# The mixer's Fourier transform: 49 rows of 64 tokens with twiddle constants in place of a 64 by 49 residue factoring over two periods

## The edit

The transform is factored with token = 64 * a + j (49 rows a of 64 tokens j). The first forward transform runs over the 49 rows (25 frequencies kept, real and imaginary, for two images: 100 columns in place of 132 for each channel), the second over the 64 positions, with another matrix for each of the 25 frequencies; the twiddles stand in these matrices. The inverse mirrors this. So 3.2 MB of matrices are loaded at the start of the rounds (two transfers of 128 rows). The buffer of two periods goes: the layernorm writes one buffer ordered by j and then a, the copies, the zeroing and the scattering copy go, and the residual is one VectorE operation per tile straight from PSUM, which also replaces GpSimd's second addition. For each round TensorE's matmuls become: input product 128 (before 98), first forward 192 with 50 columns (192 with 66), second forward 50 with 128 columns (66 with 98), output product 100 with 64 rows out (66 with 98), first inverse 192 with 25 rows out and 64 columns, in four groups of output rows (192 with 33 and 49, in two), last inverse 128 on half of the rows in each (98). The gates run in 13 tiles of up to 256 columns in place of 14 of up to 245.

```diff
-N1, N2 = 64, 49
-K1 = N1 // 2 + 1
+NA, NJ = 49, 64
+K1 = NA // 2 + 1
+NQ = 2 * K1
+CA = CH // NJ
...
-H_T = [(s, min(5, N2 - s)) for s in range(0, N2, 5)]
-A_T = [(s, min(7, MH - s)) for s in range(0, MH, 7)]
-X_T = [(s, min(5, K1 - s)) for s in range(0, K1, 5)]
-T_T = [(s, min(10, K1 - s)) for s in range(0, K1, 10)]
-Z_T = [(s, min(10, C - s)) for s in range(0, C, 10)]
-Y_T = [(s, min(7, N2 - s)) for s in range(0, N2, 7)]
-NX, NT, NZ = len(X_T), len(T_T), len(Z_T)
+def tiles_of(total, size):
+    return [(s, min(size, total - s)) for s in range(0, total, size)]
+
+
+H_T = tiles_of(NJ, 5)
+A_T = tiles_of(MH, 10)
+X_T = tiles_of(NQ, 4)
+T_T = tiles_of(NQ, 8)
+Z_T = tiles_of(C, 8)
+Y_T = tiles_of(NJ, 10)
+NX, NT, NZ, NY = len(X_T), len(T_T), len(Z_T), len(Y_T)
+X1 = 7
...
+BESIDE_LN = [[("t", n) for n in T_LATE[:1]], [("t", n) for n in T_LATE[1:]]] + [[("z", n)] for n in range(NZ)] + [[]]
...
-            ring = sb("two_periods", [128, 2 * N], at=part)
-            hm = sb("mixer_in", [128, MH, N2], at=part)
-            fa = sb("dft1", [128, 2 * K1, MH], at=part)
-            g = sb("gated", [MH, GR, X_T[0][1], 2, N2], at=part)
-            tr = sb("gate_t", [MH, TR, 2, 5 * N2], at=part)
-            ur = sb("gate_u", [MH, TR, 2, 5 * N2], at=part)
-            tm = sb("mixer_out", [2 * N2, 2, K1, C], at=part)
-            z = sb("idft2", [128, 2, N2, C], at=part)
+            ln = sb("mixer_tokens", [128, NJ, NA], at=part)
+            hm = sb("mixer_in", [128, MH, NJ], at=part)
+            fa = sb("dft1", [128, NQ, MH], at=part)
+            g = sb("gated", [MH, GR, 4, 2, NJ], at=part)
+            tr = sb("gate_t", [MH, TR, 2, 4 * NJ], at=part)
+            ur = sb("gate_u", [MH, TR, 2, 4 * NJ], at=part)
+            tm = sb("mixer_out", [128, C, NQ], at=part)
+            z = sb("idft2", [128, NJ, C], at=part)
+            f2 = sb("forward_twiddles", [128, K1, 2 * NJ], at=part)
+            i2 = sb("inverse_twiddles", [128, NJ, NA], at=part)
+            s_tw = sem("twiddles_loaded")
...
+            side += [("y", n, c2_s, n, "mid", 5) for n in range(NY) if n % 3 == 2]
...
+            mid += [("y", n, c2_s, n, "mid", n % 3) for n in range(NY) if n % 3 < 2]
...
+                sp.dma_start(f2[:, :, :].rearrange("p k j -> p (k j)"), twiddles[:, 0:TW_F2]).then_inc(s_tw, 16)
+                sp.dma_start(i2[:, :, :].rearrange("p k j -> p (k j)"), twiddles[:, TW_F2:TW_F2 + TW_I2])\
+                    .then_inc(s_tw, 16)
...
-                        for k in range(NCH - 2):
-                            pool.wait_ge(ln_s["A"].sem, ln_s["A"].done(f, k))
-                            pool.nop(nofuse=True)
-                            nc.gpsimd.tensor_copy(ring[:, N + k * CH:N + (k + 1) * CH], ring[:, k * CH:(k + 1) * CH])\
-                                .then_inc(dup_s.sem, 1)
-                    if m is not None:
-
-                        if f is not None:
-                            pool.wait_ge(h_ps.sem, h_ps.done(f))
-                        else:
-                            pool.wait_ge(c2_s.sem, c2_s.done(m - 1))
-                        pool.nop(nofuse=True)
-                        nc.gpsimd.memset(ring[:, :], 0.0).then_inc(hole_s.sem, 1)
-
-                        for k in range(NCH):
-                            tok = slice(k * CH, (k + 1) * CH)
-                            pool.wait_ge(c1_s.sem, c1_s.done(m, k))
-                            nc.gpsimd.tensor_tensor(xb[:, tok], xb[:, tok], ring[:, N + k * CH:N + (k + 1) * CH], ALU.add)\
-                                .then_inc(c2_s.sem, 1)
-
-
-                for buf in (xmi, fa, z, ring, hm):
-                    nc.gpsimd.memset(buf.ap(), 0.0).then_inc(s_init3, 1)
-                pool.wait_ge(s_init3, 5)
+
+
+                nc.gpsimd.memset(xmi[:, :, :], 0.0).then_inc(s_init3, 1)
...
-                    nc.scalar.copy(tm[:, n // NT, s:s + cnt, :].rearrange("p k c -> p (k c)"),
-                                   bank_of["t", n][0:2 * N2, 0:cnt * C]).then_inc(t_s.sem, 1)
+                    nc.scalar.copy(tm[:, :, s:s + cnt],
+                                   bank_of["t", n][:, 0:cnt * C].rearrange("p (k c) -> p c k", c=C)).then_inc(t_s.sem, 1)
...
-                        for k in range(NCH - 2, NCH):
-                            act.wait_ge(ln_s["A"].sem, ln_s["A"].done(f, k))
-                            nc.scalar.copy(ring[:, N + k * CH:N + (k + 1) * CH], ring[:, k * CH:(k + 1) * CH])\
-                                .then_inc(dup2_s.sem, 1)
...
-                        act.wait_ge(hole_s.sem, hole_s.done(m))
-                        for n, (s, cnt) in enumerate(Y_T):
-
-                            act.wait_ge(y_ps.sem, y_ps.done(m, n))
-                            ra = ring[:, :]
-                            dst = bass.AP(ra.tensor, ra.offset + N1 * s, [ra.ap[0], [N1, cnt], [N2, N1]])
-                            nc.scalar.copy(dst, bank_of["y", n][:, 0:cnt * N1].rearrange("p (a b) -> p a b", b=N1))\
-                                .then_inc(y_s.sem, 1)
...
-                        at = N1 * (s + r)
                         for b in range(2):
-                            ins = mm(bank_of["h", n][64 * b:64 * b + N1, r * MH:(r + 1) * MH],
-                                     ring[:, at:at + N2 * (N1 - 1) + 1:N2], wa1[:, b, :])
+                            ins = mm(bank_of["h", n][64 * b:64 * b + NA, r * MH:(r + 1) * MH], ln[:, s + r, :],
+                                     wa1[:, b, :])
                     ins.then_inc(h_ps.sem, 1)
 
                 def dft1(f, n):
 
                     s, cnt = A_T[n]
+                    rows = slice(0, 64 + NA)
                     free("a", n)
                     for r in range(cnt):
                         for ri in range(2):
-                            ins = mm(bank_of["a", n][64 * ri:64 * ri + N2, r * 2 * K1:(r + 1) * 2 * K1],
-                                     hm[:, s + r, :], c("f1")[:, ri * 2 * K1:(ri + 1) * 2 * K1])
+                            ins = mm(bank_of["a", n][64 * ri:64 * ri + NJ, r * NQ:(r + 1) * NQ],
+                                     hm[rows, s + r, :], c("f1", rows)[:, ri * NQ:(ri + 1) * NQ])
                     ins.then_inc(a_ps.sem, 1)
 
                 def dft2(m, n):
 
-                    b, (s, cnt) = n // NX, X_T[n % NX]
-                    rows = slice(0, 64 + N2)
+                    s, cnt = X_T[n]
                     free("x", n)
                     for r in range(cnt):
-                        ins = mm(bank_of["x", n][0:MH, r * 2 * N2:(r + 1) * 2 * N2],
-                                 fa[rows, K1 * b + s + r, :], c("f2", rows))
+                        ins = mm(bank_of["x", n][0:MH, r * 2 * NJ:(r + 1) * 2 * NJ],
+                                 fa[:, s + r, :], f2[:, (s + r) % K1, :])
                     ins.then_inc(x_ps.sem, 1)
 
                 def mixer_out(m, n):
 
-                    b, (s, cnt) = n // NT, T_T[n % NT]
+                    s, cnt = T_T[n]
                     free("t", n)
-                    pe.wait_ge(g_s.sem, g_s.done(m, 2 * (NX * b + (s + cnt - 1) // 5) + 1))
+                    pe.wait_ge(g_s.sem, g_s.done(m, 2 * T_LAST[n] + 1))
                     for r in range(cnt):
-                        tile, row = divmod(s + r, 5)
-                        ins = mm(bank_of["t", n][0:2 * N2, r * C:(r + 1) * C],
-                                 g[:, (NX * b + tile) % GR, row, :, :].rearrange("p r f -> p (r f)"), wa2[0:MH, :])
+                        tile, row = divmod(s + r, 4)
+                        for ri in range(2):
+                            ins = mm(bank_of["t", n][64 * ri:64 * ri + NJ, r * C:(r + 1) * C],
+                                     g[:, tile % GR, row, ri, :], wa2[0:MH, :])
                     ins.then_inc(t_ps.sem, 1)
 
                 def idft2(m, n):
 
-                    b, (s, cnt) = n // NZ, Z_T[n % NZ]
-                    pe.wait_ge(t_s.sem, t_s.done(m, NT * b + NT - 1))
+                    s, cnt = Z_T[n]
+                    pe.wait_ge(t_s.sem, t_s.done(m))
                     free("z", n)
                     for r in range(cnt):
-                        for ri in range(2):
-                            ins = mm(bank_of["z", n][64 * ri:64 * ri + K1, r * N2:(r + 1) * N2],
-                                     tm[:, b, :, s + r], c("i1", slice(0, 2 * N2))[:, ri * N2:(ri + 1) * N2])
+                        for b in range(2):
+                            for ri in range(2):
+                                at = 64 * b + 32 * ri
+                                ins = mm(bank_of["z", n][at:at + K1, r * NJ:(r + 1) * NJ],
+                                         tm[:, s + r, K1 * b:K1 * b + K1], c("i1")[:, ri * NJ:(ri + 1) * NJ])
                     ins.then_inc(z_ps.sem, 1)
 
                 def idft1(m, n):
 
-                    s, cnt = Y_T[n]
-                    rows = slice(0, 64 + K1)
                     if n == 0:
                         pe.wait_ge(z_s.sem, z_s.done(m))
```

(99 more changed lines are left out.)

165 lines of the change are left out of this document (72 added, 93 removed).

## What the kernel has to compute

```python
def _L1_attn_ref(x, w1, bn1_gamma, ..., bn2_var):      # x: (32, 3136, 48), H = 96
    h = jnp.einsum('bnc,hc->bnh', x, w1)
    h = jax.nn.relu(_bn(h, bn1_gamma, bn1_beta, bn1_mean, bn1_var))
    X = jnp.fft.fft(h, axis=1, norm='ortho')
    rd = jnp.diagonal(r)
    idg = jnp.diagonal(i)
    xr = jax.nn.relu(X.real * rd - X.imag * idg + rb)
    xi = jax.nn.relu(X.imag * rd + X.real * idg + ib)
    y = jnp.fft.ifft(xr + 1j * xi, axis=1, norm='ortho').real.astype(jnp.float32)
    o = jnp.einsum('bnh,ch->bnc', y, w2)
    return _bn(o, bn2_gamma, bn2_beta, bn2_mean, bn2_var)

x = _L0_conv_ref(x, ...)        # batch norm, 7x7-window attention, batch norm, MLP with GELU
t = _to_tokens(x)               # (32, 56 * 56, 48)
t = t + _L1_attn_ref(_ln_t(t), ...)
t = t + _L1_ffn_ref(_ln_t(t), ...)   # float8 and float16 rounding, 48 -> 192 -> 48
return _from_tokens(t, x)
```

## Where the time went without the edit

| what | value |
|---|---|
| time, median of 3 runs | 3314.78 us (3313.95 to 3318.06) |
| time of the profiled execution | 3318.35 us, its span 3316.6 us |
| mean granted TensorE clock | 0.978 |
| busy share of the span | PE 88%, DVE 65%, ACT 67%, POOL 24% |
| one steady round, from 2092.6 to 2226.6 us (start of one zeroing of the two periods to the next) | 134.0 us |
| TensorE, second forward transform, 128x98 f32 | x314 in the 300 us from 2000 us, busy 34.3 us |
| TensorE, last inverse transform, 97x64 f32 | x392 in the same 300 us, busy 13.2 us |

### Its profile

One profiled execution on the slowest core, in us unless ns is written; L12 is line 12 of the kernel. 1 busy time (PEld: TensorE's weight loads), 2 busy tenths in 40 slices (PEclk: granted clock), 3 DMA queues, 4 the chain that ended last, 5 costly groups with the idle time before them and its releaser, 6 DMA issues.

```text
span 3316.6 us, 118416 instructions
## 1 busy us (share of the span) xinstructions
PE 2918.0 (88%) x48232; PEld 2114.2 (64%) x48232; DVE 2150.2 (65%) x4050; ACT 2211.1 (67%) x4561; POOL 789.0 (24%) x837
## 2 busy tenths in 40 slices
PE   0089999999999789989999899899998999999987
PEld 0067777777777367567576675665756757657574
DVE  3568888888888344664755746647567475584666
ACT  0067777777777555775766757758677577685764
POOL 3022222222222402122221221222212212222123
PEclk9999999999999889999999999999999999999998
DMA  6822222222222100100101001010010010100000
GB/s 118 134 55 65 61 64 65 60 65 65 61 64 64 33 6 12 31 8 25 30 2 31 14 19 30 4 29 20 13 31 12 21 30 2 31 16 17 20 7 25
DMA packets 145984, 121.42 MB, mean 37 GB/s; under 512 B 106016, under 2 KB 139808, under 8 KB 144032
## 3 DMA queue, kind: packets, MB, share of 16 engines
q1 hardware_dynamic: 137504, 98.03, 13.7%
q0 software_dynamic: 8192, 19.28, 1.8%
HBM read 78.70 MB, written 38.54 MB: 35 GB/s over the span
## 4 chain that ended last, share of the span: by engine, by line
PE 34%; ACT 13%; DVE 12%; issue 4%; POOL 3%; DMA 0%; DVEq 0%; ACTq 0%; POOLq 0%; SPq 0%
PE bank L1006 34%; DVE tokens_tail L1279 4%; ACT gate_t L880 3%; ACT var_rstd L865 2%; POOL two_periods L827 2%; ACT gate_u L889 1%; DVE gate_t L1226 1%; DVE gate_u L1222 1%; DVE ffn_hidden L1262 1%; ACT ffn_y L907 1%; DVE ffn_y L1258 1%; ACT two_periods L979 1%; DVE gated L1236 1%; ACT squares L857 1%; ACT mlp_in L845 1%
## 5 line engine op out<-in xcount | busy, mean ns | idle before, releaser
L1006 PEld LDWEIGHTS bank<-constants,dft 113*96 113x96 f32 x2112 | 230.7, 177 | 145.3 <-issue 76.0
L804 POOL TENSOR_TENSOR out_chunk<-tokens_tail,ffn_o 128x448 f32<-128x448 f32 x112 | 116.4, 1039 | 863.2 <-DVE ffn_o L1267 863.2
L1006 PE MATMUL bank<-constants,dft 113*96 113x98 f32 x2112 | 239.1, 263 | 54.7 <-DVE gate_t L1226 43.9
L1320 DVE COPY dft<-bank 128x462 f32<-128x462 f32 x128 | 82.0, 640 | 303.9 <-PE bank L1006 303.9
L620 DVE TENSOR_REDUCE max<-bank 98x16 f32<-98x784 f32 x256 | 248.3, 970 | 43.2 <-PE bank L539 43.2
L623 DVE TENSOR_TENSOR shifted<-bank,max 98x784 f32<-98x784 f32 x256 | 249.9, 976 | 32.8
L880 ACT ACTIVATE gate_t<-bank,weights 96x245 f32<-96x245 f32 (+1 forms) x448 | 218.1, 540 | 78.9 <-PE bank L1006 78.9
L1006 PE MATMUL bank<-mlp_in,weights 64*128 64x448 f32 (+1 forms) x672 | 230.5, 602 | 45.5 <-DVE tokens_front L1251 29.1
L425 POOL TENSOR_TENSOR x_mid_group<-proj_out,x_residual 128x392 f32<-128x392 f32 x128 | 129.6, 1012 | 562.0 <-DVE proj_out L644 558.5
L1006 PEld LDWEIGHTS bank<-constants,mixer_out 98*33 98x33 f32 x6144 | 201.1, 155 | 93.1 <-issue 76.1
L857 ACT ACTIVATE squares<-bank 128x448 f32<-128x448 f32 x224 | 120.3, 537 | 189.2 <-PE bank L1006 189.1
(11 more groups left out here) (126 smaller groups left out, 6593.4 us busy)
## 6 DMA issues: line engine op xcount, KB each, us to landing
x_stats_in<-x_dram SPq DMA_DIRECT2D x32, 588.0 KB, 10.3
x_group<-x_dram SPq DMA_DIRECT2D x256, 73.5 KB, 2.6
x_residual<-x_dram SPq DMA_DIRECT2D x256, 73.5 KB, 1.9
x_mid<-x_mid_group POOLq DMA_DIRECT2D x256, 73.5 KB, 2.1
xmid_chunk<-x_mid SPq DMA_DIRECT2D x224, 84.0 KB, 2.1
out_dram<-out_chunk SPq DMA_DIRECT2D x224, 84.0 KB, 1.9
weights<-weights_dram SPq DMA_DIRECT2D x1, 1121.0 KB, 5.3
constants<-constants_dram SPq DMA_DIRECT2D x1, 471.0 KB, 8.4
```

Of the source, the lines that this page charges most:

```text
L804: nc.gpsimd.tensor_tensor(ob[:, k % 2, :], xb[:, tok], o16[:, k % 2, :], ALU.add)\
L1006: return nc.tensor.matmul(dst, lhs, rhs, start=start, stop=stop)
```

## Expected

TensorE was taken as nearly always busy in the rounds, waiting at a round's end. Terms summed to -7 us a round, -105 us in fifteen, plus 20 us once: 3315 - 105 + 20 = 3230 us, range 3150 to 3295 us.

## Timing with the edit

Faster: a run takes 3.9% less time than it did.

The kernel after takes 3185.69 us (median of 4 runs, 3181.88 to 3187.23), beside 3314.36 us for the kernel before (4 runs). The ratio is 0.961, with a 95% interval of 0.9594 to 0.9627: 129 us faster. The prediction was 3230 us, with a range of 3150 to 3295 us.

A forecast was written before the change was run, and what follows sets the result against it.

The forecast's parts named there:

- TensorE's work breaks even: TensorE's matmuls in a round: longer input product and last inverse against shorter other products, sum -1.5 us a round.
- The danger that the prediction named: First inverse: if four groups of output rows do not overlap, some 62 ns an instruction, 24 us a round, near 3,415 us.
- The input product grows with its count: Input product on TensorE: from 196 to 256 instructions, +3 us a round.
- The zeroing and the long residual cost 7 us: Round's end: removing GpSimd's zeroing saves 2 us, moving VectorE's residual operations off the path 5 us a round.
- An uncovered end of the layernorm gives back 2.5 us: Last layernorm tiles, before covered by late inverse tiles, now covered by nothing: +2.5 us a round.
- Shorter gates save 1 us: Gates in each round: shorter, saving 1 us a round.
- The load of the matrices costs 20 us once: Before the rounds: 3.2 MB of matrices must land before TensorE starts, about 27 us, of which 20 counted, once.

## Looking back

### Why the time fell, and more than forecast

The main cause is TensorE's own time in the mixer's small matmuls, and above all the first inverse product: its matmuls write four groups of output rows in turn and overlap. In the kernel after an instruction of it takes 17.1 ns (13.1 us busy over 768). With only the order of its loops changed, so that two groups alternate, it takes 28.1 ns and the kernel 3255.6 us in place of 3185.7: 70 us of the 129 us saved hang on that order. With one group at a time it takes 49.3 ns and the kernel 3373.3 us, slower than the kernel before. Two more parts of the change carry the gain beside it: the old end of the round, whose waits cost 84 us in the kernel before, and the layernorm's output in its new order, without which the kernel after takes 51 us more. Against them stand more matmuls in the input product and the last inverse, and a new wait that costs about 40 us.

Point by point, as the prediction had it for one round:

- **TensorE's work breaks even, -1.5 us.** This step failed, in its sizes. From one round of each trace, the busy times before and after are: first inverse 13.6 to 6.6 us (forecast -2, measured -7.0), output product 12.4 to 7.2 us (-2.5, measured -5.2), input product 11.3 to 12.4 us (+3, measured +1.1), last inverse 6.5 to 8.1 us (+2, +1.6), first forward 12.1 to 12.7 us (-1, +0.6), second forward 14.7 to 13.2 us (-1, -1.5). The sum is -10.4 us in place of -1.5, and TensorE's whole busy time fell by 8.5 us in a round that fell by 8.1 us (the groups overlap at their ends, so their sum is larger). The prediction took the 31 to 35 ns of the products in two groups for a rate that four groups would hardly beat, and put the output product at 50 ns where it takes 36 ns. With that product 128 rows wide, so that every matmul writes all the groups, an instruction takes 123 ns and the kernel 3206.3 us, 21 us more. The danger that the prediction named, four groups that do not overlap at 62 ns an instruction and about 3,415 us, did not come; made to happen by the order of the loops, it measured 49.3 ns and 3373.3 us.
- **The input product grows with its count, +3 us.** It took 58 ns an instruction before, and the forecast kept about that. But this rate held a weight load with a stride of 49 elements. With the tokens laid by position, so that a weight load reads in a row, it is 42 ns at the full clock (10.77 us for 256). With them laid back in the tokens' order, weight loads took 219 ns in place of 124 and the kernel 3236.8 us, 51 us more. The forecast had the larger count right and did not see the new order.
- **The zeroing and the long residual cost 7 us.** About right in mechanism, high in size: the kernel before, with the zeroing, the residual and the second addition all cut to 8 columns, went from 3314.2 to 3229.8 us, 5.5 us a round.
- **An uncovered end of the layernorm gives back 2.5 us.** The wait came as told, 2.7 us ahead of the input product, but its cost was put too low: in 11 of 15 rounds the clock fell behind it (granted clock 0.60 over the next 3.45 us) and the input product took 12.42 us in place of 10.77. With two inverse tiles moved into the gap, the kernel took 3144.4 us, 41 us less.
- **Shorter gates save 1 us.** This was not tried alone, so it is not shown.
- **The load of the matrices costs 20 us once.** Overestimated: it cost 7 us (the first matmul of the rounds came 12.3 us after PSUM's clearing began, before 5.3 us). The rate was taken from the loads of the statistics, two of 588 KB in 10.3 us, some 117 GB/s; but the two transfers of 1.6 MB landed within 10.4 us of being issued. In the stretch from 1100.0 to 1112.4 us the queues moved a mean of 330 GB/s.

Put together, removed waits and a new one cancel: TensorE was idle 10.7 us in a round before and 11.1 us after, and over all rounds 202 us before (2205.0 less 2002.9 busy) and 217 us after (2069.0 less 1851.7). This does not say that the removal was worth nothing: in the kernel before the old end of the round cost 5.5 us. The forecast had the direction from the waits and called the work even; the runs show that the work carries the net gain. The terms it had too low for TensorE (9 us a round) and too high elsewhere (the waits and gates, -5.5 us a round forecast in sum, and 13 us once) partly offset each other, which is why 3230 us came as near as it did to 3186 us: that nearness is in part luck.

Where the single runs act shows how they fit together. From the start of the second forward transform to the input product a round took 103.4 us before and 93.2 us after, and from there to the next second forward transform 30.5 and 32.2 us (means of 14 rounds). The first stretch fell by 10.2 us. Undone one by one, two groups in place of four in the first inverse bring back 4.4 us of it, the wide output product 2.1 us; in the kernel before, the shortened end of the round took 3.4 us off it. The other 2 us of that end lie in the second stretch, where the longer products and the lower clock took back more than that. These parts were measured in two different kernels, so their sum is no proof; it shows that no single one of them is the whole gain.

The output product's saving is all from its two groups of rows: 50 frequencies in the wide form took 12.3 us of TensorE, 66 before took 12.4 us. In the wide form the product takes 5.1 us more, but the stretch around it grew by 1.9 us only: 1.6 us is overlap with neighbouring groups, and 1.6 us came out of TensorE's waits for the other engines. Another 0.7 us a round was given back behind it, as the input product there ran at the full clock in more of the rounds.

### What to carry to other kernels

Where small matmuls write few output rows, count the groups of 32 or 64 output rows that neighbours in the program order touch: give each independent product (image, real, imaginary) its own group and put the group in the innermost loop. Read busy over count of the group, not the length of one instruction, which stayed at 220 ns here while the rate went from 49 to 17 ns. Lay the weights so that a load reads them in a row. When a change takes work from beside a chain of small operations on other engines, look at what TensorE has left for that time, and keep some independent matmuls for it; here a wait of 2.7 us cost another 1.65 us through the clock in 11 of 15 rounds.

### What the runs showed of the hardware

- The overlap across groups of output rows went on to four groups: 49.3, 28.1 and 17.1 ns an instruction (128 rows in, 25 out, 64 columns, f32) with one, two and four in turn. The Trainium skill ("TensorE: Matmul & The Clock Gate", "Why this matters for your kernels") puts three such groups at 2.38 times for 512 columns; four gave 2.9 times here, for 64 columns.
- A matmul of 128 output rows and 48 columns took 123 ns an instruction, and two of 64 rows took 36 ns each: the wide form is 1.7 times slower for the same work.
- Products of half the input rows, each image on its own half of rows and on its own group of output rows (the last inverse, 31.5 ns an instruction), ran hardly faster than the first forward transform with all rows in two groups (32.9 ns).
- Narrower matmuls did not pay there: with 50 columns in place of 66, the first forward transform went from 31.5 to 32.9 ns an instruction. Its output rows rose from 49 to 64; which of the two sets the rate was not tried.
- f32 weight loads of 49 columns took 124 ns from a row and 219 ns with a stride of 64 elements; the matmuls that use them went from 42 to 58 ns an instruction.
- Behind the same 2.71 us without a matmul, the granted clock fell in some rounds (0.60 over the next 3.45 us, so mostly at the lower of its two levels, 1.2 GHz) and in others the product ran at its full rate.
- The first phase, the batch statistics, ended between 151.8 and 160.3 us in the traces of eight kernels of which none differs there in its loads of the images. So differences of a few microseconds between single profiles are not the change's.
